# Unseen keys taken out by a minimum over the exponentials on VectorE instead of by mask passes on TensorE

### What does this kernel compute?

```python
def _attn(q, k, v, mask):
    scale = 1.0 / np.sqrt(HD)                      # HD = 16, 16 heads
    s = jnp.einsum('bqhd,bkhd->bhqk', q, k) * scale
    s = jnp.where(mask, s, jnp.finfo(s.dtype).min)
    a = jax.nn.softmax(s, axis=-1)
    return jnp.einsum('bhqk,bkhd->bqhd', a, v)

x = x_q + (cross_attention(ada_ln(x_q, t), ada_ln(ctx, t)) @ Wp + bp)
self_out = _attn(q, k, v, attn_mask[None, None]).reshape(b, s, d) @ attn_out_W
x = x + g_msa * self_out
x = x + g_x * (_attn(qc, kc, vc, cond_kv_mask[:, None, None, :]).reshape(b, s, d) @ co_W)
h = jax.nn.gelu(modulated_ln(x) @ mlp_W1 + mlp_b1, approximate=True)
return x + g_mlp * (h @ mlp_W2 + mlp_b2)
```

### What does the change do?

The mask passes on TensorE under the second scores are left out. The mask is turned to keys on partitions once, as before, and once more on VectorE into a tile of limits: 3.0e38 where a key is seen and 0 where it is not. After the exponentials of a masked step VectorE takes the minimum of the weights and these limits, in two instructions of 128x1024 elements, and the products wait for them. In VectorE's order this stands behind the previous step's `normalise` and ahead of the pieces and of `reduce`. The first scores keep their mask passes. The second turned copy of the mask, with its halves swapped, is gone.

```diff
 def scores(self, pe, o):
-                    if self.own:
-                        at = self.u * HALF + h * Q
-                        for i in range(GROUPS):
-                            mask = mask_swapped if i % 2 else mask_one
-                            for half in range(2):
-                                rows = slice(H * half, H * half + H)
-                                to = H - H * half if i % 2 else H * half
-                                nc.tensor.matmul(ps[to:to + H, i, :], ident_bf[rows, rows],
-                                                 mask[rows, at:at + Q].rearrange("p (o q) -> p o q", o=1)
-                                                 .to_broadcast([H, 2, Q]), start=True, stop=False)
...
-                                             self.q[rows, m, cols], start=not self.own, stop=False)
+                                             self.q[rows, m, cols], start=True, stop=False)
...
-                                                    start=False, stop=s == 1 or not self.own)
+                                                    start=False, stop=True)
...
+                def limit(self, dve, o):
+                    if not self.own:
+                        return
+                    at = self.u * HALF + o // 2 * Q
+                    for pair in range(2):
+                        both = weights_e[:, o % 2, 2 * pair:2 * pair + 2].rearrange("p i s q -> p (i s) q")
+                        dve.wait_ge(exp_done.sem, 8 * self.n + 2 * o + pair + 1)
+                        if o + pair == 0:
+                            wait_evicted(dve, mask_turn)
+                        nc.vector.tensor_tensor(both, both, mask_limit[:, at:at + Q].rearrange("p (o q) -> p o q", o=1)
+                                                .to_broadcast([P, 4, Q]), ALU.min).then_inc(limited.sem, 1)
...
 def products(self, pe, o):
-                    pe.wait_ge(exp_done.sem, 8 * self.n + 2 * o + 2)
+                    if self.own:
+                        pe.wait_ge(limited.sem, 2 * (4 * own_before[self.n] + o) + 2)
+                    else:
+                        pe.wait_ge(exp_done.sem, 8 * self.n + 2 * o + 2)
...
 class MaskTurn(Piece), def dve
-                    for unit, to in zip(self.units, (mask_one, mask_swapped)):
-                        wait_full(dve, unit)
-                        nc.vector.tensor_copy(to, bank_of(unit).bitcast(BF16)).then_inc(evicted[unit[0]].sem, 1)
+                    wait_full(dve, self.unit)
+                    turned_mask = bank_of(self.unit).bitcast(BF16)
+                    nc.vector.tensor_scalar(mask_limit, turned_mask, 0.0, LARGEST, ALU.is_ge, ALU.mult)
+                    nc.vector.tensor_copy(mask_one, turned_mask).then_inc(evicted[self.unit[0]].sem, 1)
...
 @block.vector, in the loop over attentions and steps, behind normalise
+                            attend.limit(dve, o)
                             for piece in plan[n][2 * o]:
                                 piece.dve(dve)
```

More of the change, by code:

```diff
@@ L23 @@
 SCALE = HD ** -0.5
+LARGEST = 3.0e38
 MASKED = -1e30
@@ L216, in build @@
         mean_step = signal("mean_step")
+        limited = signal("limited")
         def clear_signals():
@@ L1531, in build @@
             x_key = area(31488, 256).rearrange("p (c k) -> p c k", c=C)
-            mask_swapped = area(31744, 512, BF16)
+            mask_limit = area(31744, 512, BF16)
             k_tmp = rope_tmp[:, 0, :].rearrange("p (n c k) -> p n c k", n=2, c=C)
@@ L2294, in pe @@
                 def pe(self, pe):
-                    self.units = [take(), take()]
-                    self.unit = self.units[1]
+                    self.unit = take()
                     pe.wait_ge(mask_step.sem, 2)
-                    for unit in self.units:
-                        wait_free(pe, unit)
-                    one, two = (bank_of(unit).bitcast(BF16) for unit in self.units)
+                    wait_free(pe, self.unit)
+                    one = bank_of(self.unit).bitcast(BF16)
                     for t in range(T):
@@ L2303, in pe @@
                         last = nc.tensor.transpose(one[:, cols], mask_bias_1[:, t, :], ident_bf[:])
[L2304 to L2310, removed]
+                    last.then_inc(filled[self.unit[0]].sem, 1)
                 def dve(self, dve):
-                    for unit, to in zip(self.units, (mask_one, mask_swapped)):
-                        wait_full(dve, unit)
-                        nc.vector.tensor_copy(to, bank_of(unit).bitcast(BF16)).then_inc(evicted[unit[0]].sem, 1)
+                    wait_full(dve, self.unit)
+                    turned_mask = bank_of(self.unit).bitcast(BF16)
+                    nc.vector.tensor_scalar(mask_limit, turned_mask, 0.0, LARGEST, ALU.is_ge, ALU.mult)
+                    nc.vector.tensor_copy(mask_one, turned_mask).then_inc(evicted[self.unit[0]].sem, 1)
                     dve.wait_ge(tables_loaded.sem, 16)
@@ L2436, in build @@
                 slot_of[b, u, layer] = n
+            own_before = [sum(attend.own for attend in attends[:n]) for n in range(N)]
             def step_in(octet):
```

### What does the profiler show before the change?

How to read it: one execution, slowest core, us unless ns; L and a number is a source line. 1 busy time by engine, 2 the same in 40 slices (tenths; PEclk the granted TensorE clock), 3 DMA queues, 4 the chain that set the end, 5 groups by cost and what they waited for, 6 DMA issues and landing times.

```text
span 1036.0 us, 18837 instructions
## 1 busy us (share of the span) xinstructions
PE 901.3 (87%) x7922; PEld 534.8 (52%) x7923; DVE 576.6 (56%) x1215; ACT 420.2 (41%) x523; POOL 144.1 (14%) x267
## 2 busy tenths in 40 slices
PE   1789899877888899998998999999898999988976
PEld 1546555444445455644654546545554456646544
DVE  3355786666767655545667665456456565650110
ACT  0223343222443265167323675167322774471220
POOL 2121220111112121101112201001101002010010
PEclk9988999999999899999998999999999999999989
DMA  6900000000000000000010000000000000000000
GB/s 208 330 1 2 2 2 1 2 1 1 2 2 1 1 2 1 22 22 1 2 42 1 2 1 1 21 2 1 1 21 2 1 1 2 22 1 21 1 20 21
DMA packets 15389, 20.36 MB, mean 20 GB/s; under 512 B 856, under 2 KB 13378, under 8 KB 15298
## 3 DMA queue, kind: packets, MB, share of 16 engines
q1 hardware_dynamic: 15298, 19.08, 5.6%
HBM read 14.88 MB, written 4.19 MB: 18 GB/s over the span
## 4 chain that ended last, share of the span: by engine, by line
PE 73%; DVE 14%; ACT 6%; issue 4%; POOL 0%; DVEq 0%; ACTq 0%
PE ps L2408 11%; PE ps L2387 10%; PE ps L1719 9%; PE ps L1946 8%; PE ps L1754 8%; PE ps L1810 7%; PE ps L1662 7%; DVE neg_max L1677 5%; PE ps L1657 3%; ACT arena L1735 3%; PE ps L1915 2%; PE ps L1723 2%; PE ps L1713 2%; ACT arena L1926 1%; PE ps L2088 1%
## 5 line engine op out<-in xcount | busy, mean ns | idle before, releaser
L1677 DVE TENSOR_REDUCE neg_max<-ps 128x16 f32<-128x1232 f32 (+1 forms) x96 | 165.2, 1720 | 79.6 <-PE ps L1662 78.8
L1735 ACT ACTIVATE arena<-ps 77x1024 f32<-77x1024 f32 (+1 forms) x128 | 123.8, 1018 | 183.9 <-PE ps L1723 183.7
L1764 DVE STREAM_TRANSPOSE arena<-ps 128x512 f32<-128x512 f32 x96 | 68.7, 716 | 176.1 <-PE ps L1754 176.1
L2387 PE MATMUL ps<-arena,w 128*128 128x512 f32 x256 | 124.1, 617 | 12.2 <-ACT arena L1926 9.8
L2408 PE MATMUL ps<-w_gated,arena 128*128 128x256 f32 x512 | 117.8, 387 | 9.4 <-DVE w_gated L2370 5.0
L2408 PEld LDWEIGHTS ps<-w_gated,arena 128*128 128x128 f32 x512 | 96.7, 192 | 31.3 <-DVE w_gated L2370 8.4
L1735 ACT ACTIVATE arena<-ps,key_bias 77x1024 f32<-77x1024 f32 x64 | 67.6, 1105 | 92.5 <-PE ps L1723 92.5
L1719 PE MATMUL ps<-arena,k_ctx_all 32*77 32x256 f32 x1024 | 81.9, 406 | 16.4 <-DVE neg_max L1677 15.2
L1926 ACT ACTIVATE arena<-ps,affine 128x512 f32<-128x512 f32 x64 | 46.3, 774 | 122.4 <-PE ps L1915 122.4
L2387 PEld LDWEIGHTS ps<-arena,w 128*128 128x128 f32 x256 | 46.0, 193 | 63.1 <-issue 49.1
L1688 POOL CAST arena<-neg_max 128x32 bf16<-128x32 f32 x48 | 11.3, 235 | 455.5 <-DVE neg_max L1677 455.5
(11 more groups left out here) (155 smaller groups left out, 1256.3 us busy)
## 6 DMA issues: line engine op xcount, KB each, us to landing
out<-arena SPq DMA_DIRECT2D x8, 512.0 KB, 2.9
arena<-in_x SPq DMA_DIRECT2D x4, 512.0 KB, 5.3
arena<-in_x SPq DMA_DIRECT2D x2, 1024.0 KB, 11.4
w<-in_mlp_W SPq DMA_DIRECT2D x2, 1024.0 KB, 10.2
w_gated<-in_adaLN_W SPq DMA_DIRECT2D x1, 1536.0 KB, 7.7
arena<-in_mask SPq DMA_DIRECT2D x1, 1024.0 KB, 5.6
arena<-in_adaLN_W SPq DMA_DIRECT2D x1, 768.0 KB, 8.6
w_qkv<-in_qkv_W SPq DMA_DIRECT2D x1, 768.0 KB, 13.5
```

The lines of the kernel that those rows point to most:

```text
L1677: nc.vector.tensor_reduce(peaks[:, self.n % 2, h, :, :, 2 * m:2 * m + 2], ps[:, 0:GROUPS, 0:4 * self.keys].rearrange("p i (t s k) -> p i t ...
L1735: nc.scalar.activation(weights_e[0:self.keys, o % 2, 2 * pair:2 * pair + 2] .rearrange("p i s q -> p (i s q)"), ps[0:self.keys, 2 * pair:2 ...
L1764: nc.vector.transpose(out_t[:, o % 2], ps[:, 4 + o % 2, :]).then_inc(out_read.sem, 1)
L2387: last = nc.tensor.matmul(bank_of(self.unit), w_1[:, c, self.f * P:(self.f + 1) * P], xT_mlp[:, c, :], start=(c == 0), stop=(c == C - 1))
```

### How long did it take before?

| what | value |
|---|---|
| time, median of 3 runs | 1031.51 us (1028.36 to 1040.92) |
| the profiled execution | 1038.02 us, span 1036.0 us |
| TensorE matmul busy | 901.3 us (87%) |
| VectorE busy | 576.6 us (56%) |
| ScalarE busy | 420.2 us (41%) |
| chain that ended last | PE 73%, DVE 14%, ACT 6%, issue 4% |
| reduction of first scores, L1677, VectorE | x96, 165.2 us busy |
| exponentials, L1735, ScalarE | x192, 191.4 us busy in two groups |
| mask passes ahead of the second scores, L1713, TensorE | x256, median 376 ns of one, overlapping |

### Faster or slower?

Run time went up by 1.8%.

The changed kernel takes 1053.03 us (median of 4 runs, 1050.64 to 1054.4) against 1034.02 us before on the same chips: a ratio of 1.0178, with a 95% interval of 1.0109 to 1.0248. It is slower by about 19 us; whether by more than 2%, the interval leaves open. The forecast was 1031 us, with a range up to 1047. Ratios leave out slow executions, of which only the kernel with one minimum had any, three of ten at 1044 to 1045 us. In the profiled executions, from which all that is said of single steps is read, the span grew from 1036.0 to 1050.2 us, by 14.2 us: the one before took 1038.02 us, 4 above its median.

What follows compares the result with a forecast made beforehand. TensorE, busy 87% of the span, was taken to set the pace. Filled steps -15 us, unfilled steps +13, shorter mask turn -1 and late evictions +3 sum to near zero: 1031 us, range 1018 to 1047.

Steps and rivals of the forecast that it cites:

- the 24 steps in which MLP pieces fill TensorE: Masked steps with MLP work: the reduction still ends ahead of TensorE's own work, so each keeps 0.63 us, -15 us.
- late evictions: In the full masked steps, evictions queued behind the minimums on VectorE may cost +3 us.
- The step at 373 to 385 us: Filled step read: with the minimums the reduction would end at 383.4, before the next masked scores began at 384.88.
- the strongest to the slower side: Filled steps: VectorE's queue overruns TensorE's need by 1.5 us in 24 steps, about 1065 us; slower by over 2%: 0.12.
- The estimate of one minimum: VectorE, 128x1024: 1.2 us each, from 2.28 us for a 128x2048 tensor_tensor; 2.4 us a step, 77 us in all.
- The 8 steps with little other work: First two masked attentions, 194 to 257 us: nothing fills TensorE; reduction 2.3 us later, less 0.63: +1.6 a step, +13 us.
- The shorter turn of the mask: Turning the mask was to take less time, giving -1 us.
- The prediction's picture of a late reduction: Unfilled masked steps: normalisation, 2.4 us of minimums and an eviction start the reduction near 251.3, 2.3 us later.
- The gain side: Eight mask passes hold TensorE 0.63 us ahead of second scores; removing them from all 32 masked steps gives 20 us.

### Why was the prediction wrong?

**The main cause of the outcome is that the two minimums, 2.3 us a step, overfill VectorE's queue: they cost 24 us in all, and the mask passes that they replace give back only about 6.** With the minimum left out and nothing else changed from the changed kernel, the time was 1028.84 us against 1053.03 (0.9944 and 1.0178 of the time before). In a masked step VectorE normalises, takes the minimum, evicts and reduces in a fixed order, TensorE's next second scores need the end of that, and the products and the next normalisation follow. With the minimum VectorE is often the engine that sets the step. In the four steps of attention 14, one of the masked ones, at a granted clock of 1.00 before and after, VectorE went from 22.0 us busy of 31.8 to 30.6 of 34.2, and TensorE, busy for 30.7 us of the 31.8, was now busy for 27.9 of the 34.2. This is not the clock's doing: where it was 1.00 in all three kernels, the minimum cost 4.1 us (attention 14) and about 5 us (attentions 19 and 20) against the kernel without it.

**The step that failed is the one on the 24 steps in which MLP pieces fill TensorE: there VectorE was said to have room, so that each keeps the time of its mask passes, 15 us in all ("About 24 steps are of this kind: -15 us"), less 3 us for late evictions.** Forecast was thus -12 us, measured +3.7. The parts, from the profiled executions, in us:

| masked steps | forecast: passes out, minimum in | measured: passes out | minimum in | both |
|---|---|---|---|---|
| 8 in attentions 4 and 5 (little other work on TensorE) | -5, +18: +13 | +1.3 | +9.4 | +10.7 |
| 24 in attentions 9, 10, 14, 17, 19, 20 (filled) | -15, +3: -12 | -10.6 | +14.2 | +3.7 |

(Each group of attentions is taken with the step that leads into it. "Passes out" is the kernel without mask passes and without minimums against the one before.) The step at 373 to 385 us, in attention 9, that the forecast was read from does behave as said. There the minimum is hidden, and attentions 9 and 10, 8 of the 24 steps, gained 2.1 us, just as they did without a minimum (99.0 and 98.9 us). The other 16, in attentions 14, 17, 19 and 20, lasted 7.1 to 10.9 us before the change, where the one read lasted 11.8. TensorE was busy nearly all of those too (30.7 of 31.8 us in attention 14), but a full TensorE did not mean that VectorE had 2.4 us to spare. In attention 14 one round of VectorE's queue, from one normalisation to the next, took 7.9 us without any idle time already before the change, and 9.8 us after it. There the three steps that had lasted 7.6, 7.1 and 7.6 us grew to 8.6, 9.1 and 8.1; the one of 9.4 fell to 8.4. Over these 16 steps the minimum cost 14 us against the same kernel without it (45.9 + 47.8 + 86.7 = 180.4 us and 41.8 + 42.9 + 81.5 = 166.2 us), where the removal of the mask passes alone had given 8.4. The prediction named this way as the strongest to the slower side, at 1065 us, and gave it too little weight.

**The estimate of one minimum, 1.2 us, was right.** It was worked out from a tensor_tensor of twice the size, which took 2.28 us, and it took 1.199 us. The Trainium skill ("VectorE: DVE Perf Modes", the TRN2 errata section) gives (N+151)/0.96 ns for an fp32 tensor_tensor add; for N = 1024 that is an estimate of 1224 ns, and this trace, with a minimum over fp32 and bf16, agrees to about 2%.

**The 8 steps with little other work came out near the forecast, +10.7 us for +13, but by two misses that offset each other.** The reduction was to start 2.3 us later in each of them; the minimum cost 9.4 us there and not 18, as in four of the eight it cost 0.6 us or less. Nor was it so that nothing fills TensorE there: in one step of attention 4 it was busy for 9.2 of 9.65 us before the change. The forecast had read one step of attention 5 and put it for all eight. And the removal of the mask passes gave nothing (77.9 us before, 79.2 without passes or minimum, of a forecast gain of 5), since TensorE's granted clock fell from 0.98 to 0.89 over this stretch. The prediction had no term for the clock. With six idle passes (matmuls whose result nothing reads) on TensorE ahead of each wait there, the changed kernel's 88.6 us became 85.4.

**The small terms.** The shorter turn of the mask was to give 1 us; the stretch ahead of the masked attentions took 188.0 us instead of 187.5.

**The first half of the minimum was nearly free.** With one minimum a step instead of two the time was 1035.62 us, 0.9998 of the time before, against 0.9944 with none and 1.0178 with both: the first costs about 5.6 us, the second 18.6, each with several us of doubt. In the masked stretches of the profiled executions it is 4.9 and 18.8. That fits a queue that in many steps has room for 1.2 us but not for 2.4, and it is why a reading of slack at one place says nothing on 2.4 us everywhere.

**Another order in the queue did not help.** With the reduction put ahead of the minimum the kernel took 1056.07 us. The second scores then waited 36.0 us for the reduction instead of 54.1, near the 33.8 without minimums, but the products waited for the minimum instead (14.5 us in 19 waits), and norm work behind it came late. The prediction's picture of a late reduction was right for the order that was built, but too narrow.

**The gain side was also over-valued, 0.63 us for each of 32 steps.** Behind a reduction that the minimum makes late, the mask passes are worth 0.55 us a step: putting them back beside the minimum gave 1070.54 us, 17.5 more. Where the minimum is absent, their removal gave only about 6 us (0.9944 of the time before, 0.9912 to 0.9975). Part of the rest went into TensorE's clock. Over whole executions it was granted 0.966 to 0.978 in the 19 before and 0.954 to 0.966 in the 10 without mask passes and minimums. In four steps of attentions 4 and 5 it was 0.94, 0.89, 1.00 and 1.00 before, and 0.82, 0.86, 0.84 and 0.81 without. Six idle passes ahead of each wait in these two attentions brought the clock of their stretch from 0.89 to 1.00 and its time from 79.2 to 74.3 us. The Trainium skill ("TensorE: Matmul & The Clock Gate", "What's actually happening") says that the throttled state is the default and activity releases it; the trace agrees, with more work done in less time. That kernel took 1023.32 us, 0.9877 of the time before (0.9824 to 0.9929), which overlaps with the 0.9944 without idle passes.

**What stays open.** In the changed kernel the same idle passes left the whole at 1053.47 us, though their own stretch fell by 3.2 us: the stretch that follows took 3.3 us longer, with the same 770 matmuls at a clock of 0.94 instead of 1.00. The low clock had moved. What decides where it falls, and which part of the 19 us it accounts for in the changed kernel, was not measured. The time before also spread from 1028 to 1041 us, so the loss is known to some us only: 19.0 by the medians, 14.2 between the two profiled executions.

### What carries over to other kernels?

Work moved off a busy engine is free only where the receiving engine has slack in that step, in its own order; read that step by step over the whole run, the shortest steps first, since the longest one is the most forgiving. An average does not tell it: in attention 14 the average idle time of VectorE in a step was as long as the work that was moved to it. Here, reordering the full queue only changed who waited. When passes are taken from TensorE just behind a wait, look at the granted clock of those steps before counting their time as a gain.

### What did the runs show of the hardware that was not expected?

- Removing work can lower the granted clock so far that TensorE is busy longer: in the same step (attention 5, its first) it was busy for 8.44 us with 72 matmuls at a clock of 0.81, without mask passes and minimums, and for 7.10 us with 80 at 1.00 before; and 48 idle passes shortened a stretch of nine steps from 79.2 to 74.3 us.
- A minimum over two SBUF operands on VectorE held up GpSimd. With the reduction first, GpSimd's casts and subtractions start together with the minimum. Timeline of that kernel:

```profile
596.30 2.36 DVE L1742 TENSOR_TENSOR arena<-arena 128x1024 f32<-128x1024 f32 x2
...
596.44 1.13 POOL L1690 CAST arena<-neg_max 128x32 bf16<-128x32 f32 x1 [17.91 <-DVE neg_max L1679]
...
597.66 1.11 POOL L1692 TENSOR_TENSOR max_rest<-neg_max,arena 128x32 f32<-128x32 f32 x1
```

  and of the changed kernel, beside no minimum:

```profile
605.32 0.21 POOL L1690 CAST arena<-neg_max 128x32 bf16<-128x32 f32 x1 [4.40 <-DVE neg_max L1679]
605.61 0.25 POOL L1692 TENSOR_TENSOR max_rest<-neg_max,arena 128x32 f32<-128x32 f32 x1
```

  The small operations take 1.1 us each instead of 0.21 and 0.25: each ends about when one of the two minimums does. Over the whole execution their means are 0.54 us with the reduction first, and 0.23 and 0.26 in the changed kernel, where no minimum runs beside them. The Trainium skill ("SBUF — State Buffer", "Who interferes with whom") has it that a VectorE instruction with two SBUF inputs contends with a GpSimd instruction that reads SBUF; the trace agrees.
